# Delta rule: features by pairs of heads, with the raw projection rolled once for both signs

**Profiler page.** The page is one execution under the profiler, slowest core; times in us unless marked ns, Lnnn a source line. Parts: engine busy times, 40 slices in busy tenths (PEclk is TensorE's granted clock), DMA queues, the critical chain, the costliest instruction groups (busy, mean ns, idle before and its releaser), DMA issues. The chain is left out here.

```text
span 1069.6 us, 24066 instructions; the slowest of 8 cores (1040.1 to 1069.6 us)
## 1 busy us (share of the span) xinstructions
PE 840.6 (79%) x10179; PEld 567.8 (53%) x10179; DVE 698.2 (65%) x1518; ACT 472.4 (44%) x1193; POOL 116.8 (11%) x99
## 2 busy tenths in 40 slices
PE   3666647888694776758498999999999668799977
PEld 1111112322442465757355667888877546678755
DVE  4567665999583599967645656777777331455644
ACT  0000006862254562612144555677777224467545
POOL 0000010000002000000203000000000003466550
PEclk9789988899796888559777878999999866899989
DMA  9999920000102875000250041001100480235300
GB/s 270 328 338 343 339 97 0 0 0 1 48 1 88 218 219 151 1 2 4 58 172 20 4 80 37 23 4 45 57 4 4 154 301 12 85 99 200 139 20 3
DMA packets 17068, 106.14 MB, mean 99 GB/s; under 512 B 1953, under 2 KB 6465, under 8 KB 7233
## 3 DMA queue, kind: packets, MB, share of 16 engines
q1 hardware_dynamic: 16962, 104.61, 30.8%
HBM read 87.73 MB, written 0.10 MB: 82 GB/s over the span
## 5 line engine op out<-in xcount | busy, mean ns | idle before, releaser
L1618 PE MATMUL lstm_psG<-lstm_wi_less,lstm_xm 128*32 128x128 f32 (+1 forms) x3056 | 181.3, 327 | 0.7 <-ACT lstm_wi_less L1410 0.7
L1627 PE MATMUL lstm_psG<-lstm_w,lstm_hT 128*32 128x256 f32 x2016 | 151.9, 404 | 2.6 <-issue 2.4
L322 PE MATMUL emb_acc<-gene_ring 128*64 128x512 f32 x312 | 86.6, 688 | 58.4 <-DVE gene_ring L299 58.3
L1618 PEld LDWEIGHTS lstm_psG<-lstm_wi_less,lstm_xm 128*32 128x32 f32 x3056 | 116.7, 116 | 16.7 <-ACT lstm_wi_less L1410 1.7
L299 DVE TENSOR_TENSOR gene_ring<-gene_ring 128x2048 f32<-128x2048 f32 x39 | 89.4, 2292 | 53.4 <-DMA gene_ring<-in_genes 53.4
L1627 PEld LDWEIGHTS lstm_psG<-lstm_w,lstm_hT 128*32 128x32 f32 x2016 | 74.7, 114 | 47.5 <-ACT lstm_hT L1440 12.4
L322 PEld LDWEIGHTS emb_acc<-gene_ring 128*64 128x64 f32 x312 | 21.6, 151 | 122.5 <-DVE gene_ring L299 94.2
L561 DVE TENSOR_TENSOR_SCAN mamba_state<-mamba_dA,mamba_du 128x1088 f32<-128x1088 f32 x32 | 74.3, 2401 | 0.1
L1431 ACT ACTIVATE lstm_sig<-lstm_psG 128x256 f32<-128x256 f32 x128 | 49.1, 383 | 49.5 <-PE lstm_psG L1627 48.8
L615 PE MATMUL mamba_psO<-mamba_state,mamba_wa 128*128 128x512 f32 x128 | 61.9, 610 | 9.8 <-DVE mamba_state L561 9.7
L287 ACT ACTIVATE emb_feat<-emb_swap_ps 128x512 f32<-128x512 f32 x1 | 1.0, 1027 | 146.3 <-PE emb_swap_ps L334 146.3
(11 more groups left out here) (478 smaller groups left out, 1559.5 us busy)
## 6 DMA issues: line engine op xcount, KB each, us to landing
gene_ring<-in_genes SPq DMA_DIRECT2D x39, 1120.0 KB, 15.9
group_w_ring<-in_g_w SPq DMA_DIRECT2D x8, 2048.0 KB, 12.5
delta_y_rolled<-delta_y SPq DMA_DIRECT2D x16, 896.0 KB, 5.5
group_ring<-in_g_qkv SPq DMA_DIRECT2D x8, 1224.5 KB, 9.4
lstm_w<-in_lstm SPq DMA_DIRECT2D x1, 2560.0 KB
lstm_w<-in_lstm SPq DMA_DIRECT2D x1, 2048.0 KB, 10.2
lstm_maskB<-lstm_mask_rows SPq DMA_DIRECT2D x1, 2048.0 KB, 15.6
lstm_maskB<-lstm_mask_rows SPq DMA_DIRECT2D x1, 1536.0 KB, 17.5
```

The lines of the kernel that those rows point to most:

```text
L322: ins = nc.tensor.matmul(acc[half * ROWS:(half + 1) * ROWS, q * HALF:(q + 1) * HALF], rows[:, EMB + P:EMB_ROW], rows[:, lo:lo + HALF], sta ...
L1618: ins = mm(gate_bank(g, lo, hi, slice(j * TRACK_ROWS, (j + 1) * TRACK_ROWS)), xm[:, t % 2, e * PICKS:(e + 1) * PICKS, :].rearrange("p k b ...
L1627: ins = mm(gate_bank(g, lo, hi, slice(j * TRACK_ROWS, (j + 1) * TRACK_ROWS)), hT[:, g, j * TRACK_ROWS:(j + 1) * TRACK_ROWS], w("wh")[:, e ...
```

**Old kernel.**

| what | value |
|---|---|
| time, median of 3 | 1069.07 us (1054.28 to 1086.83) |
| profiled execution | 1071.37 us |
| its span, slowest core | 1069.6 us |
| PE busy | 840.6 us (79%) |
| DVE busy | 698.2 us (65%) |
| ACT busy | 472.4 us (44%) |
| DMA, all queues | 106.14 MB |
| DMA in 324 to 430 us | 18.10 MB, 171 GB/s |

**Task.**

```python
def _dpfp(x):
    x = jnp.concatenate([jax.nn.relu(x), jax.nn.relu(-x)], axis=-1)
    x = jnp.concatenate([x * jnp.roll(x, i, axis=-1) for i in range(1, N_ROLL + 1)], axis=-1)
    return x / x.sum(-1, keepdims=True)
...
    qkvb = jnp.einsum('lbd,ed->lbe', h, W_qkvb).reshape(slen, bsz, N_HEAD, 3 * D_HEAD + 1)
    q, k, v, beta = jnp.split(qkvb, [D_HEAD, 2 * D_HEAD, 3 * D_HEAD], axis=-1)
    beta = jax.nn.sigmoid(beta)
    q = _dpfp(q)
    k = _dpfp(k)
    denom_acc = jnp.cumsum(k, axis=0)
    denominator = jnp.einsum('lbhd,lbhd->lbh', denom_acc, q)[..., None]
...
    def step(W, inp):
        qt, kt, vt, bt = inp
        v_old = jnp.einsum('bhd,bhde->bhe', kt, W)
        delta = bt * (vt - v_old)
        W = W + jnp.einsum('bhd,bhe->bhde', kt, delta)
        out = jnp.einsum('bhd,bhde->bhe', qt, W)
        return (W, out)
    _, out = jax.lax.scan(step, W0, (q, k, v, beta))
    out = SCALE * out / (denominator + EPS)
```

**Modification.** Two heads are taken as a pair. The projection is laid out so that one matmul gives the keys of both heads on 128 partitions, another their queries. ScalarE copies the raw projection (XA) and also writes both signs of its relu (Y0). The DMAs roll the raw projection, so that each roll is moved once for both signs; the rows that wrap around within a head are computed with the opposite sign by a small TensorE projection (WN, XN). VectorE's product takes max or min with 0 of the rolled rows and multiplies with relu of either sign in one instruction (four units per pair: two rolls, two signs). Z has one buffer. The Grams work on 64 partitions of one head, both heads of a pair share the four banks, and each unit adds its query sums to a PSUM bank (psV) by four 32-column matmuls with 512 moving columns; at the end two transpositions turn the sums. The value copies move from ScalarE to VectorE, ahead of the products.

```diff
 PARTS = CHAINS // SIDE
-PART_READY = DHEADS // PARTS
-YUNITS = 2 * 2 * 2
-ZUNITS = 2 * ROLLS
-STRAIGHT = 112
-ROLL_DMAS = 3
+UNITS = 2 * ROLLS
+ZUNITS = 2 * UNITS
+ROLL_DMAS = 4
 VCOLS = DDIM + 1
 GRAM_AT = {"kk": (0, SEQ - 1), "kq": (SEQ - 1, 2 * SEQ - 1), "sum": 2 * SEQ - 1}
...
     A["delta"] = pack(np, DELTA_COLS, {
         "kq": kq.reshape(-1, P).T,
...
         V = sb("v", [P, PAIRS, DHEADS, VCOLS])
         beta = sb("beta", [P, PAIRS, DHEADS])
-        Y0 = sb("y0", [P, 2, 2, TOKENS])
-        YR = sb("y_rolled", [P, 2, ROLLS, 2, TOKENS])
-        Z = sb("z", [P, 2, ROLLS, BATCH, 2 * SEQ + 1])
+        Y0 = sb("y0", [P, 2, 2, 2, TOKENS])
+        XA = sb("xa", [P, 2, TOKENS])
+        XN = sb("xn", [SIDE, 2, TOKENS])
+        WN = sb("wn", [P, DHEADS // 2, SIDE])
+        YR = sb("x_rolled", [P, 2, ROLLS, 2, TOKENS])
+        Z = sb("z", [P, UNITS, BATCH, 2 * SEQ + 1])
+        pick = sb("pick", [P, 2, 2 * SIDE - 1])
+        sums = sb("sums", [P, TOKENS // 4])
         sumk, nal, al = (sb(k, [P, DHEADS, PAIRS]) for k in ("sumk", "nal", "al"))
         rb = sb("rb", [P, PAIRS])
...
             return slice(lo, lo + SIDE)
-        def feature_bank(h, u):
-
-            return psB[:, 2 + u, :] if h == 1 else psY[:, u, :]
+        def feature_bank(p, kq, u):
+
+            return psB[:, 2 + u, :] if (p, kq) == (0, 1) else psY[:, u, :]
+
...
-            for h in range(DHEADS):
-                sp.wait_ge(s["y0"], (h + 1) * YUNITS)
-                for i in range(1, ROLLS + 1):
-                    for lo, hi in ((0, STRAIGHT), (STRAIGHT, P - i), (P - i, P)):
-                        to = (lo + i) % P
-                        sp.dma_start(YR[to:to + hi - lo, h % 2, i - 1, :, :], Y0[lo:hi, h % 2, :, :]
-                                     ).then_inc(s_rolled[h % 2][i - 1], 16)
+
+            def roll_by(p, roll, kq):
+
+                i = roll + 1
+                if p >= 2:
+                    sp.wait_ge(s["z"], (p - 2) * ZUNITS + (roll + 1) * ZUNITS // ROLLS)
+                for hd in range(2):
+                    lo, hi = hd * DDIM, (hd + 1) * DDIM
+                    row = kq * 4 + hd * 2
+                    sp.dma_start(YR[lo + i:hi, p % 2, roll, kq, :], XA[lo:hi - i, kq, :]
+                                 ).then_inc(s_rolled[p % 2][roll][kq], 16)
+                    sp.dma_start(YR[lo:lo + i, p % 2, roll, kq, :], XN[row + 2 - i:row + 2, p % 2, :]
+                                 ).then_inc(s_rolled[p % 2][roll][kq], 16)
+
+            for p in range(DHEADS // 2):
+                order = ((0, 0), (1, 0), (0, 1), (1, 1)) if p < 2 else ((0, 0), (0, 1), (1, 0), (1, 1))
+                sp.wait_ge(s["xn"], p + 1)
+                for kq, roll in order:
+                    sp.wait_ge(s["xraw"], 2 * p + kq + 1)
+                    roll_by(p, roll, kq)
...
-            def project(h):
-
-                if h >= 2:
-
-                    act.wait_ge(s["z"], (h - 1) * ZUNITS)
+            def project(p):
+
                 for kq in range(2):
+                    if p >= 1:
+                        for roll in range(ROLLS):
+                            rolled(act, p - 1, roll, kq)
+                    act.wait_ge(s["yps"], 2 * p + kq + 1)
                     for u in range(2):
-                        if kq == 0:
-                            act.wait_ge(s["yps"], 2 * h + u + 1)
-                        for part, sign in enumerate((1.0, -1.0)):
-                            a(Y0[part * DDIM:(part + 1) * DDIM, h % 2, kq, u * HALF:(u + 1) * HALF],
-                              feature_bank(h, u)[kq * DDIM:(kq + 1) * DDIM, :], ACT.Relu, scale=sign).then_inc(s["y0"], 1)
+                        ins = a(XA[:, kq, u * HALF:(u + 1) * HALF], feature_bank(p, kq, u), ACT.Copy)
+                    ins.then_inc(s["xraw"], 1)
+                    if kq == 0:
+                        if p >= 2:
+                            act.wait_ge(s["z"], (p - 1) * ZUNITS)
+                        act.wait_ge(s["nxps"], p + 1)
+                        for u in range(2):
+                            ins = a(XN[:, p % 2, u * HALF:(u + 1) * HALF], psQ[u * SIDE:(u + 1) * SIDE, :], ACT.Copy)
+                        ins.then_inc(s["xn"], 1)
+                    for u in range(2):
+                        for side, sign in enumerate((1.0, -1.0)):
+                            ins = a(Y0[:, p % 2, kq, side, u * HALF:(u + 1) * HALF], feature_bank(p, kq, u),
+                                    ACT.Relu, scale=sign)
+                    ins.then_inc(s["y0"], 1)
             project(0)
+            act.wait_ge(s["bps"], 1)
+            a(beta[:, :, :], psB[:, 1, 0:PAIRS * DHEADS].rearrange("p (j h) -> p j h", h=DHEADS), ACT.Sigmoid
+              ).then_inc(s["beta"], 1)
             project(1)
-            act.wait_ge(s["bps"], 1)
-            a(beta[:, :, :], psQ[:, 0:PAIRS * DHEADS].rearrange("p (j h) -> p j h", h=DHEADS), ACT.Sigmoid
-              ).then_inc(s["beta"], 1)
-            for j in range(PAIRS):
-                act.wait_ge(s["vps"], j + 1)
-                a(V[:, j, :, 0:DDIM], values_bank(j).rearrange("p (h d) -> p h d", d=DDIM), ACT.Copy
-                  ).then_inc(s["v"], 1)
-            act.wait_ge(s["zeros"], 2)
+            act.wait_ge(s["zeros"], 3)
...
-                if h + 2 < DHEADS:
-                    project(h + 2)
-                if h >= 1:
...
+                    project(p + 2)
+                for hd in range(2):
+                    place_diagonal(2 * p + hd)
+            act.wait_ge(s["gs"], UNITS * DHEADS // 2)
+            a(sums[:, :], psV[:, 0:TOKENS // 4], ACT.Copy).then_inc(s["sums"], 1)
+            act.wait_ge(s["v"], PAIRS)
...
+            kq_cols = W[:, at["kq"][0]:at["kq"][1]].rearrange("p (a x d) -> p a x d", x=4, d=DDIM)
+            v.tensor_scalar_mul(WN[:, :, 0:8].rearrange("p a (x w) -> p a x w", w=2), kq_cols[:, :, :, DDIM - 2:DDIM], -1.0
+                                ).then_inc(s["wn"], 1)
+            for j in range(PAIRS):
+                dve.wait_ge(s["vps"], j + 1)
+                v.tensor_copy(V[:, j, :, 0:DDIM], values_bank(j).rearrange("p (h d) -> p h d", d=DDIM)
+                              ).then_inc(s["v"], 1)
+
...
-            def features(h):
-
-                if h >= 2:
-
-                    dve.wait_ge(s["zsum"], h - 1)
-                for roll in range(ROLLS):
-                    dve.wait_ge(s_rolled[h % 2][roll], (h // 2 + 1) * 16 * ROLL_DMAS)
+            def features(p, units):
+
+                for unit in units:
+                    roll, side = unit // 2, unit % 2
+                    if p >= 1:
+                        dve.wait_ge(s["gs"], UNITS * (p - 1) + unit + 1)
                     for kq in range(2):
-                        v.tensor_tensor(Z[:, h % 2, roll, :, kq * SEQ:(kq + 1) * SEQ],
-                                        YR[:, h % 2, roll, kq, :].rearrange("p (b l) -> p b l", l=SEQ),
-                                        Y0[:, h % 2, kq, :].rearrange("p (b l) -> p b l", l=SEQ), ALU.mult
-                                        ).then_inc(s["z"], 1)
-
-            def z_of(h, roll):
-                return Z[:, h % 2, roll, :, SEQ:2 * SEQ]
-
-            def sum_rolls(h):
-                dve.wait_ge(s["z"], (h + 1) * ZUNITS)
-                v.tensor_tensor(ZQ[:, h, :].rearrange("p (b l) -> p b l", l=SEQ), z_of(h, 0), z_of(h, 1), ALU.add
-                                ).then_inc(s["zsum"], 1)
+                        dve.wait_ge(s["y0"], 2 * p + kq + 1)
+                        rolled(dve, p, roll, kq)
+                        v.scalar_tensor_tensor(Z[:, unit, :, kq * SEQ:(kq + 1) * SEQ],
+                                               YR[:, p % 2, roll, kq, :].rearrange("p (b l) -> p b l", l=SEQ), 0.0,
+                                               Y0[:, p % 2, kq, side, :].rearrange("p (b l) -> p b l", l=SEQ),
+                                               ALU.min if side else ALU.max, ALU.mult).then_inc(s["z"], 1)
...
+            def read_gram(h):
+
                 gram = gram_bank(h)
-                dve.wait_ge(s["gs"], h + 1)
+                dve.wait_ge(s["gs"], UNITS * (h // 2 + 1))
...
                 rk = V[:, :, h, DDIM]
                     dve.wait_ge(s["beta"], 1)
                 o.after(v.tensor_tensor(rb[:, :], rk, beta[:, :, h], ALU.mult))
                 o.after(v.scalar_tensor_tensor(nal[:, h, :], rk, -1.0, rb[:, :], ALU.mult, ALU.mult))
-                v.tensor_scalar_mul(al[:, h, :], nal[:, h, :], -DSCALE)
                 lo, hi = GRAM_AT["kk"]
                 v.tensor_tensor(GA[:, h, :, 1:], gram[:, :, lo:hi], wide(nal[:, h, :], SEQ - 1), ALU.mult)
                 lo, hi = GRAM_AT["kq"]
                 v.tensor_tensor(S[:, h, :, :], gram[:, :, lo:hi], w("upto").unsqueeze(1).broadcast_to([P, PAIRS, SEQ]),
                                 ALU.mult).then_inc(s["gsread"], 1)
-                if h == PART_READY:
-                    dve.wait_ge(s["zeros"], 2)
+
+            for p in range(DHEADS // 2):
```

(171 more changed lines are left out.)

**Effect.** Slower: a run takes 3.8% more time than it did.

The changed kernel takes 1102.03 us (median of 4; 1096.83 to 1106.51) against 1070.33 us before, a ratio of 1.0378 with a 95% interval of 1.0228 to 1.0529: slower by 32 us by the medians, where 9 were forecast. In the profiled executions the stretch from the delta layer's first instruction on VectorE to the last block transposition grew from 103.2 us (325.4 to 428.59) to 146.4 us (330.8 to 477.14). On core 5 of the same executions the span grew from 1045.2 to 1087.6 us and the stretch from 104.8 to 144.4 us: the stretch accounts for nearly the whole loss.

A forecast was written before the change was run, and what follows sets the result against it. TensorE was to bound the delta layer's feature stage: Grams from about 362 us, sixteen units 51, unhidden projections 6, eight read-outs 17, ending at 436 against 427.7, about 9 us later. Predicted 1079 us, range 1055 to 1106.

The forecast's parts named there:

- Half of the rolled bytes go, hence most of the 29.4 us of waiting: Delta layer's feature stage: halving the rolled bytes removes most of VectorE's 29.4 us of idling for rolled rows.
- The fused product costs no more: VectorE in the delta layer's feature stage: the 32 products fused with max or min still cost 1.22 us each.
- TensorE becomes the limit: Delta layer's Grams: doubled matmuls, column sums and waits for read-outs make TensorE the limit, ending at 436 against 427.7.
- column sums: TensorE, each unit: eight 512-column instructions, 0.5 us each alone, 1.3 us in all if the strips overlap threefold.
- two row halves: TensorE's Gram matmuls: 30 ns each expected; without overlap of the halves 58 ns, 16 units costing 29 us more, 1107 us.
- The serial order costs more than the change saves, about 9 us: Delta layer: one Z buffer and filled Gram banks make TensorE and VectorE wait for each other; end about 9 us later.
- Slower by over 2%: Whole kernel: outcome given chance 0.30; its strongest way was row halves that do not overlap, 1107 us.

**Why the prediction failed: rolls of 62 rows on two DMA engines of sixteen.**

The main cause of the slowdown is how many DMA engines a roll can use. The change rolls 62 or 63 rows of a head at once (by 2 or by 1 partition) where the kernel before rolled 112 and a remainder. While only rolls by 2 (62 rows) were in flight the changed kernel showed a DMA share of 0.12 to 0.13 and 51 GB/s, two engines of sixteen; with only rolls by 1 (63 rows) it was 0.51 at 150 GB/s, and in the kernel before 0.96 to 0.98 at 246 to 270 GB/s. Rolls by 1 that were issued behind unfinished rolls by 2 came late too: two of them, issued by 438.5 us, were waited for until 450.07, while the share was 0.13. VectorE's wait for rolled rows rose from 29.4 to 54.6 us; without the start of the layer, 16.1 us of the wait before, it rose from 13.3, and this rise of 41 us is about what the stretch up to the last transposition grew (103.2 to 146.4 us). Issuing the same bytes as 48 rows and a remainder took the kernel from a ratio of 1.0378 to the kernel before to 1.0139, and VectorE's wait to 18.1 us; doing so for the rolls by 2 alone left 7.8 us and 1061.51 us beside 1057.29. The counter-proof lies in the kernel before: with 124 rows for 112, and the same bytes in as many DMAs, it took 1148.23 us beside 1057.29, its rolls at a share of 0.25 to 0.26, four engines.

The one buffer of the raw projection passes a slow roll on: ScalarE may not overwrite it until the rolls have landed and waited 61.1 us for them in the changed kernel. That it is not the cause by itself is shown by the 48-row pieces, which kept the buffer: there ScalarE waited 20.2 us, and with only the rolls by 2 cut, 13.3.

The Trainium skill, page "DMA: Bandwidth & Descriptors", section "Why a DMA increments its semaphore by 16 and not by 1", says that a DMA uses the largest number of engines up to 16 that divides the outermost dimension of both its sides. Worked out from that, it is 16 for 112 and 48 rows, 9 for 63, 2 for 62 and 4 for 124. The traces agree for 62 rows (0.12 to 0.13 of 16 engines) and 124 rows (0.25 to 0.26), and come near it for 63 (0.51, where nine of sixteen always busy would be 0.56).

Point by point:

- "Half of the rolled bytes go, hence most of the 29.4 us of waiting": this is the step that failed. The bytes did halve (16.78 to 8.39 MB), but the forecast priced a roll by its bytes at the old rate, and its sum held no wait for rolled rows at all; while rolls by 2 ran alone the rate was a fifth of the old one, and the wait became 54.6 us. The kernel before cut its rolls into 112 rows and a remainder, and the forecast did not ask why. Nor were the 29.4 us all there to win: 16.1 were the start of the layer, and 12.1 us of that kind remained, as a wait for the first values, when the rolls were left out altogether.
- "The fused product costs no more": right, 1219 ns against 1221.
- "TensorE becomes the limit": wrong in the kernel as it was changed, where it waited 16.9 us for VectorE before its Grams; nearer to right with the rolls left out, where VectorE waited 33.9 us for TensorE. A unit (one roll and one sign of a pair) was put at 3.2 us and took some 2.6: its column sums took 0.6 us where 1.3 were forecast. The two row halves do overlap, 64 matmuls of 64 rows in 2.0 us, 31 ns each, where 64 of 128 rows took 3.7 us. The forecast had 30 ns for these, though the row that it named for it, 1.15 us for 32, gives 36.
- "The serial order costs more than the change saves, about 9 us": the waits of the serial order are there, but not the loss. With the rolls left out altogether the kernel took 0.9989 (0.9942 to 1.0036) of the time before, and VectorE waited 18.2 us for a pair's Grams, 13.2 for values and 2.5 for a free buffer of products (Z), 33.9 us in the place of 29.4. So the change had no net gain to win here even with free rolls.
- Slower by over 2% was given 0.30, by another way: that the two row halves would not overlap. That 1102 us lay inside the range of 1055 to 1106 was luck, as the reason was one that the forecast did not have.

What remains open: with 48-row pieces the kernel is still 1.4% (0.7 to 2.1) over the kernel before. Its trace shows 18.1 us of waiting for rolled rows, SyncE issuing DMAs back to back at 0.6 to 0.7 us each, and ScalarE waiting for the one buffer of the raw projection. Which of the two is the limit there was not tried: the kernel without rolls lifts both at once.

**What to carry to other kernels.**

Before counting the bytes that a changed DMA saves, ask over how many engines its row count spreads, and read the DMA share beside GB/s: a steady 1/8 or 1/4 was a number of engines here, not a slow memory. Cut a row count such as 62 into a well-spread piece (48 or 112 rows here) and a remainder, but count the DMAs as well, since the issuing engine takes its time for each. And when a wait is taken away, look at what the same engine will wait for next.

**What the hardware showed that was not expected.**

The row count of a DMA can matter more than its bytes: 124 rows instead of 112, with the same bytes, cost 91 us in the kernel before, and half the bytes in 62 and 63 rows were slower than all of them in 112. An engine moved 26 GB/s when two or four were at work, and 16 to 18 when nearly all were (246 to 270 GB/s at a share of 0.96 to 0.98) or about half (150 GB/s at 0.51). SyncE's issue of one DMA, about 0.7 us, stretched to 3.31 us while rolls by 2 were in flight.
